# Part of an index search moved into the first phase of a two-layer graph kernel

### What is the reference?

```python
edge_index = jnp.stack([src, dst])
h = jnp.maximum(_layernorm(x, axis=-1), 0.0)
# layer 1: per edge an MLP of edge_attr_3 makes the weights of a tensor product of the
# gathered rows h[src], h[dst]; gated messages are summed by destination
x = x + _L0_gnn_ref(h, src, dst, edge_attr_3, edge_attr_10, edge_weight, L0_gnn_W1, L0_gnn_W2)
h = jnp.maximum(_layernorm(x, axis=-1), 0.0)
# layer 2: attention of 4 heads over the edges of each destination, softmax by segment
x = x + _L1_gnn_ref(h, edge_index, L1_gnn_Wq, L1_gnn_Wk, L1_gnn_Wv, L1_gnn_Wout)
```

### What does the change do?

Four of the 14 search chunks (56 tiles) run in phase one, two tiles in each of the 28 groups, in a free part of the PSUM bank `small`. VectorE makes the masks every seventh group and decodes the four chunks at once after phase one. The slices in phase one are 22 instead of 17. In the middle stage ten chunks are left: five before the blocks of destination rows and five beside them, with four slices in seven blocks instead of nine slices in nine steps. The halved products move to another area, so that the masks have their own.

```diff
-    SLICE1 = {g: d for d, g in enumerate(g for g in range(-1, NG) if g not in (2, 5, 8, 11, 14, 16, 17, 20, 22, 24, 25, 27))}
+    SLICE1 = {g: d for d, g in enumerate(g for g in range(-1, NG) if g not in (3, 7, 11, 15, 19, 23, 27))}
...
-    C1 = 5
+    S1 = NG // PAIRS
+    C1 = S1 + 5
     STEPS = NCHUNK - C1
...
     # ScalarE
+            def count_early(g, j):
+                t = 2 * g + j
+                act.wait_ge(s_diff1, t + 1)
+                nc.scalar.activation(below[:, t % 4], early_in, ACT.Sigmoid, bias=bias_q[:, t:t + 1], scale=256.0,
+                                     accum_out=greater[:, t:t + 1]).then_inc(s_cnt1, 1)
...
                     dense_square(SLICE1[g])
+                count_early(g, 0)
                 if past(g, 0):
                     gates(g - 1)
...
                 multiply(g, b, BY_ACT[1])
                 if next1:
                     turned(g + 1, 1 - b, range(1, 2))
+                count_early(g, 1)
                 if next2:
                     deviation(g + 2)
...
     # TensorE
+            def search_early(g, j):
+                t = 2 * g + j
+                pe.wait_ge(s_S, g // PAIRS + 1)
+                if past(t, 0):
+                    pe.wait_ge(s_cnt1, t)
...
+                nc.tensor.matmul(early_parts[:, t:t + 1], of, one_col[:], start=True, stop=True)
+                nc.tensor.matmul(early_in, of, dhi[:], start=True, stop=False)
+                nc.tensor.matmul(early_in, of, dlo[:], start=False, stop=True).then_inc(s_diff1, 1)
...
                 product(g, b, 3)
+                search_early(g, 0)
                 if past(g, 0):
                     sum_first(g - 1)
...
                 product(g, b, 5)
+                search_early(g, 1)
...
     # VectorE
                 multiply(g, b, 1)
+                if g % PAIRS == 0:
+                    search_steps(g // PAIRS)
...
-            for j in range(STEPS):
-                for i, d in enumerate(slices_of(j)):
+            for j in range(NBLK):
+                for d in slices_of(j):
                     dense_sums(d, dsum_p)
                     v.drain()
                     dense_centre(d, dsum_p)
...
+                dst_centre(j)
+                if j > 0:
+                    dst_scale(j - 1)
+                if j > 0 and j <= STEPS:
+                    decode(C1 + j - 1)
+                if j < STEPS:
+                    search_steps(C1 + j)
```

More of the change, by code:

```diff
@@ L86, in build_gnn @@
     NBLK = NG // NB
-    C1 = 5
+    S1 = NG // PAIRS
+    C1 = S1 + 5
     STEPS = NCHUNK - C1
     D2 = len(SLICE1) + 2
-    PER = -(-(ND - D2) // STEPS)
-    assert NBLK * NB == NG and NBLK < STEPS
+    assert NBLK * NB == NG and 0 < STEPS < NBLK and S1 * PAIRS == NG and ND - D2 <= NBLK
     def slices_of(j):
-        return range(D2 + j * PER, min(D2 + (j + 1) * PER, ND))
+        return range(D2 + j, min(D2 + j + 1, ND))
     MARKS = (0, 10, 18, NG - 2, NG)
     assert all(m in SLICE1 for m in MARKS[1:-1])
+    SPREADS = (1, 8, 16, 22)
+    assert all(g in SLICE1 and c * PAIRS <= g < (c + 1) * PAIRS for c, g in enumerate(SPREADS)) and len(SPREADS) == S1
     LEAD1 = 4
@@ L175, in build_gnn @@
         at += NR * MOUT * 3
+        first_half = part(agg, at, 2 * FIRST, HID // 2, OG)
+        at += 2 * FIRST * (HID // 2) * OG
         assert at <= T * FEAT
@@ L246, in build_gnn @@
         numer = part(turned_area, 0, 2, HEADS * F1, GA + 1)
-        late = sb("halves_or_steps", [P, CT * P // 2 + 4 * T])
-        first_half = part(late, 0, 2 * FIRST, HID // 2, OG)
+        late = sb("steps_and_stats", [P, CT * P // 2 + 4 * T])
         vb = sb("src_everywhere", [P, CT * P])
@@ L259, in build_gnn @@
         greater = sb("counts_greater", [P, T])
-        found_i = sb("found_i", [P, CT], I32)
-        found_pad = sb("found_f", [P, 2, 16])
+        found_i = sb("found_i", [P, S1 * CT], I32)
+        found_pad = sb("found_f", [P, 2, S1 * CT])
         found_f = found_pad[:, :, 0:CT]
@@ L361, in build_gnn @@
         parts_at = [bank[:, 2 * T:2 * T + 8].rearrange("p (m j) -> p m j", j=2) for bank in found_in]
+        early_in = small[:, P + GA * HID:P + GA * HID + T]
+        early_parts = small[:, P + GA * HID + T:P + GA * HID + T + S1 * CT]
+        assert P + GA * HID + T + S1 * CT <= 512
         is_last_p = part(small, 0, T)
@@ L373, in build_gnn @@
         at += BW
-        assert at <= 512 and CT <= 16
+        assert at <= 512
         terms = tens[1][:, :].rearrange("p (n t) -> p n t", t=GA + 1)
@@ L468, in build_gnn @@
         s_S = sem("steps_ready")
+        s_diff1 = sem("early_differences_ready")
+        s_cnt1 = sem("early_counts_ready")
         s_diff = sem("differences_ready")
@@ L621, in _ @@
                     store_runs(MARKS.index(g) - 1)
+                if g in SPREADS:
+                    c = SPREADS.index(g) + 1
+                    sp.wait_ge(s_S, c)
+                    spread_src(c)
             store_runs(len(MARKS) - 2)
-            for c in range(1, C1 + 1):
+            for c in range(S1 + 1, C1 + 1):
                 sp.wait_ge(s_S, c)
                 spread_src(c)
-                if c == 1:
+                if c == S1 + 1:
                     sp.wait_ge(s_fixd, 16)
                     sp.dma_start(run[:, :, :], rs_rows).then_inc(s_back, 16)
-                if c == 2:
+                if c == S1 + 2:
                     store(GAP[0])
-                if c == 3:
+                if c == S1 + 3:
                     load(GAP[0] + 2)
@@ L907, in compare @@
                 for i in pairs:
-                    act.wait_ge(s_diff, c * PAIRS + (i + 1))
+                    act.wait_ge(s_diff, (c - S1) * PAIRS + (i + 1))
                     bank = found_in[i % 2]
@@ L914, in compare @@
                     last.then_inc(s_cnt, 1)
-            for c in range(C1):
+            for c in range(S1, C1):
                 compare(c, range(PAIRS))
-                if c < len(GAP):
-                    dense_square(GAP[c])
-                    dense_deviation(GAP[c])
+                if c - S1 < len(GAP):
+                    dense_square(GAP[c - S1])
+                    dense_deviation(GAP[c - S1])
             def dst_square(j):
@@ L930, in dst_deviation @@
                                      bias=eps[:, 0:1], scale=1.0 / FEAT).then_inc(s_dd, 1)
-            for j in range(STEPS):
-                for i, d in enumerate(slices_of(j)):
+            for j in range(NBLK):
+                for d in slices_of(j):
                     dense_square(d)
-                    if i == 0 and j < NBLK:
-                        dst_square(j)
+                dst_square(j)
+                for d in slices_of(j):
                     dense_deviation(d)
-                if j < NBLK:
-                    dst_deviation(j)
-                compare(C1 + j, range(PAIRS))
+                dst_deviation(j)
+                if j < STEPS:
+                    compare(C1 + j, range(PAIRS))
             def src_square(g, b):
@@ L1056, in turn_emb @@
                     pe.wait_ge(s_embS, n)
+                if past(n, 1):
+                    pe.wait_ge(s_cnt1, 2 * (n - 1))
                 nc.tensor.transpose(small[0:GA * EMB, 0:P], embB[:].rearrange("p t c -> p (t c)"), ident[:]
@@ L1063, in hidden_product @@
                     pe.wait_ge(s_hid, n)
+                    pe.wait_ge(s_cnt1, 2 * (n - 1) + 1)
                 nc.tensor.matmul(small[:, P:P + GA * HID], embT[:], w1bd[:], start=True, stop=True).then_inc(s_hps, 1)
@@ L1110, in sum_first @@
                 sum_tiles(first_half, HID // 2, 0, FIRST).then_inc(s_sumA, 1)
+            def search_early(g, j):
[3 more added lines that the diff above has]
+                    pe.wait_ge(s_cnt1, t)
+                if fits(g + 1):
+                    if j == 0:
+                        pe.wait_ge(s_embS, g + 2)
+                    else:
+                        pe.wait_ge(s_hid, g + 2)
+                of = steps[:, t % CT * P:(t % CT + 1) * P]
+                nc.tensor.matmul(early_parts[:, t:t + 1], of, one_col[:], start=True, stop=True)
+                nc.tensor.matmul(early_in, of, dhi[:], start=True, stop=False)
+                nc.tensor.matmul(early_in, of, dlo[:], start=False, stop=True).then_inc(s_diff1, 1)
             def group(k, b):
@@ L1151, in search @@
                 for i in pairs:
[L1152 to L1155, removed]
+                    if i == 0 and past(c, S1):
+                        pe.wait_ge(s_cnt, (c - S1) * PAIRS)
+                    elif i > 1 or past(c, S1):
+                        pe.wait_ge(s_cnt, (c - S1) * PAIRS + (i - 1))
                     bank = found_in[i % 2]
@@ L1177, in _ @@
             pe.wait_ge(s_vmix, NG)
-            search(0, range(PAIRS))
+            search(S1, range(PAIRS))
             cross(FEAT, 0)
-            for c in range(1, C1):
-                search(c, range(PAIRS))
-            for c in range(C1, NCHUNK):
+            for c in range(S1 + 1, NCHUNK):
                 search(c, range(PAIRS))
```

(64 more changed lines are left out.)

### What does the profiler show before the change?

One profiled execution on the slowest core, in us unless ns is written; L12 is line 12 of the kernel. 1 busy time (PEld: TensorE's weight loads), 2 busy tenths in 40 slices (PEclk: granted clock), 3 DMA queues, 4 the chain that ended last, 5 costly groups with the idle time before them and its releaser, 6 DMA issues.

```text
span 1177.1 us, 15707 instructions
## 1 busy us (share of the span) xinstructions
PE 786.5 (67%) x4467; PEld 590.3 (50%) x4467; DVE 933.0 (79%) x1754; ACT 830.8 (71%) x2399; POOL 799.3 (68%) x796
## 2 busy tenths in 40 slices
PE   1367878787878887878862523334677777777763
PEld 0145656575756665656651312212455555656552
DVE  6578888888887778787647778787799999999982
ACT  1447887878787968788735658677677877878860
POOL 6777777777777777772005777777777777765654
PEclk9997888888878887889775555555799999999986
DMA  5122121213121113111024334443000000000000
GB/s 134 26 47 58 31 60 29 62 29 91 37 64 27 36 27 92 26 32 36 6 98 165 122 98 131 128 128 98 20 14 11 12 11 12 11 10 9 10 8 7
DMA packets 41914, 60.37 MB, mean 51 GB/s; under 512 B 18705, under 2 KB 32325, under 8 KB 41572
## 3 DMA queue, kind: packets, MB, share of 16 engines
q1 hardware_dynamic: 13464, 46.79, 12.8%
q0 software_dynamic: 25184, 12.32, 6.6%
q10 hardware_dynamic: 3180, 0.26, 0.2%
HBM read 40.33 MB, written 19.37 MB: 51 GB/s over the span
## 4 chain that ended last, share of the span: by engine, by line
PE 27%; ACT 23%; DVE 22%; DVEq 11%; DMA 7%; issue 5%; POOL 4%; SPq 0%; ACTq 0%; POOLq 0%
PE sums L1096 19%; ACT features_or_rows L979 7%; DVEq L1801 5%; ACT h1d_or_products L822 4%; POOL x_rows L688 4%; DMA out_dram<-xin 3%; DMA xin<-in_x 3%; PE tens L1087 3%; ACT L968 3%; DVE run L1790 3%; DVE tens L1762 2%; DVE h1d_or_products L1446 2%; DVE dcen L1459 2%; ACT run L970 2%; ACT L834 2%
## 5 line engine op out<-in xcount | busy, mean ns | idle before, releaser
L688 POOL DMA_INDIRECT x_rows<-in_x,src_index x196 | 201.6, 1028 | 73.4 <-issue 44.5
L715 POOL DMA_INDIRECT out_dram<-agg_or_stacks,scatter_index x196 | 193.0, 984 | 84.7 <-issue 59.4
L708 POOL DMA_INDIRECT agg_or_stacks<-run_sums,sum_row_index x196 | 199.6, 1018 | 64.8 <-issue 59.1
L688 POOL DMA_INDIRECT x_rows<-in_x,dst_index x196 | 200.4, 1022 | 60.6 <-issue 57.0
L1096 PE MATMUL sums<-h1d_or_products,ident 128*128 128x192 f32 x896 | 203.8, 400 | 3.3 <-DVE h1d_or_products L1446 3.3
L1096 PEld LDWEIGHTS sums<-h1d_or_products,ident 128*128 128x128 f32 x896 | 195.5, 244 | 6.6 <-DVE h1d_or_products L1446 3.5
L1446 DVE TENSOR_TENSOR h1d_or_products<-tens,hid 128x768 f32<-128x768 f32 x140 | 130.5, 952 | 72.0 <-PE tens L1091 71.6
L822 ACT ACTIVATE h1d_or_products<-tens,hid 128x48 f32<-128x48 f32 x896 | 174.7, 330 | 1.6 <-PE tens L1091 1.6
L979 ACT ACTIVATE features_or_rows<-stack_turned,is_last 128x132 f32<-128x132 f32 x196 | 85.9, 519 | 52.6 <-DVE stack_turned L1772 52.6
L1160 PE MATMUL sums<-one_column,halves_or_steps 128*128 128x1 f16 x112 | 22.1, 197 | 130.9 <-DVE halves_or_steps L1601 96.1
L1160 PEld LDWEIGHTS sums<-one_column,halves_or_steps 128*128 128x128 f16 x112 | 14.2, 126 | 152.1 <-DVE halves_or_steps L1601 96.2
(11 more groups left out here) (331 smaller groups left out, 2265.6 us busy)
## 6 DMA issues: line engine op xcount, KB each, us to landing
src_everywhere<-src_by_columns SPq DMA_DIRECT2D x14, 896.0 KB
xin<-in_x SPq DMA_DIRECT2D x27, 449.5 KB
out_dram<-xin SPq DMA_DIRECT2D x27, 449.5 KB
x_rows<-in_x,src_index POOLq DMA_INDIRECT x196
x_rows<-in_x,dst_index POOLq DMA_INDIRECT x196
run<-run_sums SPq DMA_DIRECT2D x1, 3136.0 KB, 10.6
agg_or_stacks<-run_sums,sum_row_index POOLq DMA_INDIRECT x196, 3.4
out_dram<-agg_or_stacks,scatter_index POOLq DMA_INDIRECT x196, 2.1
```

The lines of the kernel that those rows point to most:

```text
L688: nc.gpsimd.indirect_dma_start(xs[:, t, side, :], None, x, bass.IndirectOffsetOnAxis(ap=idx[:, t:t + 1], axis=0)).then_inc(s_gath[g % LEAD ...
L708: nc.gpsimd.indirect_dma_start(aggr[:, t, :], None, rs, bass.IndirectOffsetOnAxis(ap=ridx[:, t:t + 1], axis=0)).then_inc(s_rsg[t // GA], 16)
L715: nc.gpsimd.indirect_dma_start(out, bass.IndirectOffsetOnAxis(ap=sidx[:, t:t + 1], axis=0), aggr[:, t, :], None, bounds_check=N - 1, oob_i ...
```

### How long did it take before?

| what | value |
| --- | --- |
| time, median of 3 runs | 1176.51 us (1173.69 to 1179.67) |
| the profiled execution | 1178.89 us, span 1177.1 us |
| busy: VectorE, ScalarE, GpSimd, TensorE | 933.0, 830.8, 799.3, 786.5 us |
| last sums of phase one on TensorE end at | 608.27 us (chain) |
| first query product of the attention starts at | 829.67 us (chain) |
| gathers of found sums in the window 620 to 920 us | 196, all of them |
| scatters of output rows in the same window | 25 |
| 640 to 660 us: GpSimd transfers | 12 |
| 680 to 900 us: GpSimd transfers per 20 us | 15 or 16 |
| 920 to 1040 us: GpSimd transfers per 20 us | 14 to 17 |
| GpSimd waits between 600 us and the end: the transfers of found sums for row numbers, scatters for the attention's rows | 4.3 us, 25.3 us |
| one sigmoid over 128x196 on ScalarE, reading its accumulator | 419 ns, 196 ns |
| search product of one tile in the middle stage, granted clock mostly 0.50 | 197, 323 and 364 ns (three products) |
| a mask of steps for one chunk on VectorE | 1199 ns |

### What was predicted before the run?

GpSimd's queue was to end the kernel: 1140 + 27 us of phase one growth = 1167 us, against 1177 - 60 + 27 = 1144 us for compute. Predicted 1166 us, 8 times in 10 between 1148 and 1183.

### Did it help?

Slower: a run takes 0.96% more time than it did.

The changed kernel takes 1189.43 us (median of 10 runs, 1186.71 to 1190.34); the kernel before, 1177.86 us (10 runs, 1173.69 to 1180.84). The ratio is 1.0096 with a 95% interval of 1.0082 to 1.011: slower by about 1%. The profiled execution has a span of 1187.0 us, against 1177.1 us before.

What follows compares the result with a forecast made beforehand.

Steps and rivals of the forecast that it cites:

- the main term: Phase one: it grows by 27 us, from 11 us for slices, 14 us for search tiles and 2 us for masks.
- The step that failed: Phase one: two search tiles put about 0.5 us a group on the chain, 14 us, and four masks 2 us.
- The slices: Phase one: a group takes 20.2 us with a dense slice, 18.0 us without; five more slices cost 11 us.
- The path after phase one: After phase one: GpSimd's gathers and scatters take 511 us and end at 1140 us plus phase one's growth, after the attention.
- two paths: From phase one's end to the kernel's end: middle stage then attention, and GpSimd's queue; the change shortens only the first.
- the compute path: Middle stage, then attention: attention starts some 60 us earlier relative to phase one's end; this path ends at 1144 us.
- The way to a slower kernel that the forecast named: Phase one: both search tiles whole on every group's chain, 49 us longer, GpSimd ending near 1189 us; slower by over 0.5%: 0.15.

### Why was the prediction wrong on the main term and right on the path?

**The main cause.** The change lengthened phase one by 43.9 us (last sums at 608.3 us before, 652.2 us after), while all that follows became only 34.0 us shorter (568.8 to 534.8 us): +9.9 us between the two spans. About half of the lengthening, 21.1 us, is one wait. The hidden product (a small TensorE product for the next group, whose result scales that group's terms) shares a bank of PSUM with the early search and waits until ScalarE has counted this group's first search tile; TensorE transposes the next group's operands only behind it. With nothing altered but the order, the hidden product made and read ahead of that search tile, phase one ended at 631.1 us instead of 652.2 us and the kernel took 1165.4 us instead of 1189.4 us.

**The step that failed: what the early search costs in phase one.** The forecast put 0.5 us a group on the chain, in all 28 groups, 14 us, from the durations of the added instructions, and 2 us for the masks. With the 11 us for the slices that made phase one 27 us longer; 43.9 us came. These 17 us are most of the distance from the forecast end of 1167 us to the span of 1187.0 us. The runs show another form of the cost. With the search moved but the dense slices left where they were, phase one grew by 24.6 us instead of 16. Fourteen groups with a slice took 21.7 us each on average instead of 20.3 us; eleven without one took 200.5 us together instead of 198.3 us. So most of the cost, about 19.6 us of the 24.6, fell in groups with a slice: what counts is where the added instructions stand, more than their own time. In a group with a slice ScalarE waits for VectorE's centred slice, squares it, loads a table and counts; the hidden product waits for that count, for 60.9 us in 19 groups of the trace after, 3.2 us each. The code of the change said so: the wait for the count stands in its lines for the hidden product. The forecast looked at the added work and at TensorE's and ScalarE's order, and not at which old instruction got a new wait.

**The slices.** Five more slices in phase one were forecast to cost 11 us. Alone they cost 7.8 us (phase one ended at 616.1 us) and the kernel took 1165.6 us. Together with the search they cost more than that: 7.8 and 24.6 us are 32.4 us, and both together 43.9 us. An estimate for the 11.5 us between: five more groups with a slice pay the search's 1.4 us (21.7 less 20.3), 7 us, and three groups without a slice took 19.4 to 19.5 us in the changed kernel instead of 18.0, 4.5 us; in these three the long sums ran at a granted clock of 0.65 to 0.66. No run separates the two.

**The path after phase one was right.** The forecast had two paths, and named GpSimd's queue as the one that would end the kernel. It does: 194.4 + 59.4 us for the gathers and 193.0 + 62.4 us for the scatters, 509 us in the trace after against 511 us forecast, with no wait for an engine once the gathers have begun. From the end of phase one to the end of the kernel the forecast was 532 us (1140 less 608.3), and 534.8 us came. With the scatters of the last six groups left out the kernel took 1169.2 us: the compute path had gained 54.4 us (568.8 to 514.4 us from the end of phase one; 60 us were forecast), and GpSimd's queue kept 20.4 us of that. The balance is 43.9 - 54.4 + 20.4 = +9.9 us.

**The way to a slower kernel that the forecast named** (both search tiles whole on the chain of every group, phase one 49 us longer, 1189 us) hit the time by luck: with the search alone the groups without a slice pay 0.2 us each and those with one 1.4 us, in which a wait stands that the forecast did not have.

**Free columns in a shared bank.** The Trainium skill, "PSUM — Partial Sum Buffer", section "PSUM bank collisions raise a hardware error", says that accesses of two engines to the same bank and the same quadrant of partitions must be kept apart by semaphores, even at different columns. By that rule free columns in the bank `small` are not free of order. The trace agrees as far as it can: the product and the count touch different columns on the same 128 partitions, the kernel orders them by a semaphore, and the wait cost 21.1 us. No run here shows what happens without it.

**What stays open.** With the hidden product ahead of the search tile phase one is still 22.8 us longer than before. The slices alone are 7.8 us of that. The other 15 us were not isolated. They lie in groups of both kinds: with the slices alone a group without a slice took 17.8 to 18.0 us and one with a slice 19.7 to 20.3 us, in this run 18.4 to 18.6 and 19.8 to 21.6 us. The stretch on ScalarE from the slice's square to the multiplication is back near its old length (3.74 us; 3.58 us before). The sums are not what grew: over the same 25 groups their 1200 products are busy 235.7 us, against 235.0 us with the slices alone, at a mean granted clock of 0.78 against 0.81. The new order has waits of its own: from 100 to 640 us ScalarE waits 42.7 us for the hidden product, against 11.4 us in the changed kernel, and TensorE stands idle 39.2 us ahead of the search tiles, 19 times (the profile names no releaser). Whether these waits or the added work make the 15 us was not tried.

### What carries over to other kernels?

Work that is put into gaps of a full pipeline is priced not by its own duration alone, but also by the waits that old instructions get from it, here 21.1 us: list every old instruction whose wait the change alters, above all those that share a PSUM bank, and find what the released engine stands behind. Before moving work off a long stage, add up the queue that runs beside that stage to the end, here 392 indirect transfers of 1.3 us on GpSimd: a gain larger than that queue's slack was lost, and the end moved only with the start of the queue (534.8 us from the end of phase one to the end of the kernel, with 652.2 and with 631.1 us). Then also ask which part of a change brings the gain: here five slices alone gave 1165.6 us, as much as slices and search together with the hidden product ahead of the search tile (1165.4 us).

### What was not expected of the hardware?

The count's sigmoid added no table load. Before, ScalarE loaded a table 27 times ahead of the gates' tanh; after, it loads one 28 times ahead of the count (1283 ns each, as before), and none ahead of the tanh. The Trainium skill, "ScalarE: Activation LUTs", section "Table sets: the hidden batching unit", lists tanh in the set that sigmoid heads; the trace agrees.

TensorE took two search tiles, six products, in each group without a slice at almost no cost: eleven such groups took 200.5 us with the search alone and 198.3 us before, although TensorE was busy for 407.6 of the 500 us from 100 to 600 us before, and for 419.7 us with the search.
